# Layer norm's factor by Ln and Exp, new merge orders, and the key projection ahead of its bias

### What is the reference?

```python
def _L0_cond_ref(seq1, seq2, seq_len1, Wq, bq, Wk, bk, ...):
    key = jnp.concatenate([seq1 + b_prev, seq2 + b_self], 1)
    k = (key @ Wk + bk)...
    # masked softmax over the first input's keys and each token's own key
    return attn @ Wo + bo

def _layer(x, ...):
    x = x + local_attention(q, k, v) @ wo
    h = shift_token(x)
    mu = h.mean(-1, keepdims=True)
    var = h.var(-1, keepdims=True)
    h = (h - mu) / jnp.sqrt(var + 1e-05) * lg + lb
    a, g = jnp.split(h @ w1 + b1, 2, axis=-1)
    h = a * jax.nn.gelu(g, approximate=False)
    return x + h @ w2 + b2
```

### Which lines change?

Layer norm's factor becomes exp(-0.5 ln(variance + eps)), both on ScalarE, and the reciprocal goes. The tables are loaded by hand: one that holds both Ln and Exp, changed for Gelu's before the first Gelu of each layer and changed back after the last. All merge orders (cuts and letters) are drawn up anew. In the setup the first key projection waits for the permuted key weights alone, and the bias product comes after it; layer 0's weights are issued by ScalarE after its first copy, layer 1's by ScalarE once the first sequence's parts are placed; the key parts are placed before the key mask, and only the mask waits for the end of the setup. The second feed-forward product (down) is as before.

```diff
 ORDER = dict(
-    PE=((57, 24, 27, 1),
+    PE=((57, 24, 27, 1),
...
-    DVE=((56, 22, 27, 1),
+    DVE=((55, 21, 26, 1),
...
-    Activation=((56, 24, 26, 0),
+    Activation=((54, 24, 26, 0),
...
-    Pool=((57, 10, 22, 0),
+    Pool=((56, 8, 17, 0),
...
-            load(raw[:, :, D:2 * D], wk.rearrange("(k p) n -> p k n", p=P), key_loaded)
+            load(raw[:, :, D:2 * D], wk.rearrange("(k p) n -> p k n", p=P), wk_loaded)
...
+                place(cKT, "ck_placed", "key_high", 1, 0, seq, (0, 1, 5))
+                place(cKT, "ck_placed", "key_mid", 1, 1, seq, (2, 3))
+                if seq == 0:
+                    sp.wait_ge(setup_done, 1)
                 sp.dma_start(cKT[PACK - 1:PACK, :, :], key_mask[seq:seq + 1, :].rearrange("p (a t) -> p a t", a=1)
                              .broadcast_to([1, CH, N])).then_inc(S["ck_placed"], 16)
-                place(cKT, "ck_placed", "key_high", 1, 0, seq, (0, 1, 5))
-                place(cKT, "ck_placed", "key_mid", 1, 1, seq, (2, 3))
...
             sp.wait_ge(setup_pool, 14)
-            sp.wait_ge(setup_done, 1)
             place_parts(0)
             load_maxima(0)
-            load_layer(sp, 1)
             load_residual(0)
...
-            act.wait_ge(setup_pool, 10)
-            nc.scalar.activation(spare[:, 1, 2:3], ln_eps[:, :], ACT.Exp).then_inc(setup_act, 1)
-            act.wait_ge(key_loaded, 16 * KEY_LOADS)
-            load_layer(act, 0)
             def key_biased():
+                act.wait_ge(setup_pool, 10)
+                load_layer(act, 0)
                 act.wait_ge(setup_wide, 7)
...
+            def parts_placed():
+                act.wait_ge(S["ck_placed"], upto(0, "ck_placed", PER["ck_placed"]))
+                act.wait_ge(S["cq_placed"], upto(0, "cq_placed", PER["cq_placed"]))
+                load_layer(act, 1)
+
+            tables = {"Exp": "natural_log_exp_and_others", "Gelu": "gelu_and_others"}
+            def use(table):
+                nc.scalar.preload_act_table_set(tables[table])
+            use("Exp")
...
                 elif name == "variance":
                     act.wait_ge(SL[l]["variance"], upto(seq, "variance", 1))
-                    nc.scalar.activation(std_s, ps[:, N0 + 1, 0:N], ACT.Sqrt, bias=ln_eps[:, :]).then_inc(SL[l]["std"], 1)
+                    nc.scalar.activation(log_s, ps[:, N0 + 1, 0:N], ACT.Ln, bias=ln_eps[:, :]).then_inc(SL[l]["log"], 1)
+                    act.wait_ge(SL[l]["log"], upto(seq, "log", 1))
+                    nc.scalar.activation(rstd_s, log_s, ACT.Exp, scale=-0.5).then_inc(SL[l]["rstd"], 1)
                 elif name == "hidden":
                     f = t
...
+                    if f == 0:
+                        use("Gelu")
                     act.wait_ge(SL[l]["w1_out"], upto(seq, "w1_out", f + 1))
...
                         nc.scalar.activation(gate[0:HREST, f % 2, :], ps[GREST:LASTW, N0 + f % 2, 0:N], ACT.Gelu,
                                              bias=b1_s[GREST:LASTW, l, W1T - 1:W1T]).then_inc(SL[l]["gelu"], 1)
+                        use("Exp")
...
-            def key_bias_product():
+            def key_permuted():
+                pe.wait_ge(setup_wide, 2)
+            def other_products():
                 pe.wait_ge(setup_wide, 4)
                 bias_product(0, D, 0)
-            def other_products():
                 pe.wait_ge(setup_wide, 5)
...
             dve.wait_ge(setup_pool, 11)
-            dve.wait_ge(key_loaded, 16 * KEY_LOADS)
-            widen(0)
+            dve.wait_ge(wk_loaded, 16)
             permute(1)
             def key_side():
+                dve.wait_ge(key_loaded, 16 * KEY_LOADS)
+                widen(0)
                 dve.wait_ge(setup_b, 1)
...
                 elif name == "variance":
-                    dve.wait_ge(SL[l]["std"], upto(seq, "std", 1))
-                    V.reciprocal(rstd_s, std_s).then_inc(SL[l]["rstd"], 1)
                     dve.wait_ge(SL[l]["rstd"], upto(seq, "rstd", 1))
```

More of the change, by code:

```diff
@@ L125 @@
     PE=((57, 24, 27, 1),
-        "SSARASNSSASASARSARSAANARRNNSAANNAANAASAARASSSRANAAASASSSANSAASSAARSARAANARRASRNAASRASSARNARRNASSAASA"
-        "ARSSSAASSRASAANNSNNNSSNSSAASSARSAASSARSRNRARSRANSA"),
-    DVE=((56, 22, 27, 1),
-        "SRRRRAASASSASSASAANSARNARSRARNANSSNAAAAAASANNAASSSSAAAASAARASSSSAASNRRNARRRRARNAAAASSNASASAASAAAASAS"
-        "SSAASASRAANNSANNASNAARNSAARSSSSRSRSRSRSSNRNNAASNSS"),
-    Activation=((56, 24, 26, 0),
-        "NASASSAAARSASANSAAARNNRAAAASARSSANRAANSNNSAASAASSSRSSASASSASSAARNAARSNARAARNRAASRANARASASSAAARSASAAS"
-        "RSSRARSSANANNRNNRNSNSSSSNAAASSSSNAASAARASARSSRRRAS"),
-    Pool=((57, 10, 22, 0),
-        "RRSSSSRRRRSSRSSRRRRNNNAARRNARANNNSSSSRANSASSSAASASSRRRRNNAAAAAAASSSSASAASSSASSSSSSSSSSSSSSSSSSSSSARR"
-        "AAAAANNNRRNNAAAAAAARNNAAANNANANAAAAAAAAAAAAAAAAAAA"),
+        "NASRASAASSASSRANRSRSARASNASNARSASSANARAASNAASSSSNASAASSAANRAANARSARARSAARNAAARAANSAARRSASNRASSASANRN"
+        "SSSSNSAANNASSSSNRNARSSSASASANASASAARAASANRASRRARAS"),
+    DVE=((55, 21, 26, 1),
+        "RRRRASAAASSNAASASSSSASARSRANNRRSSSAAAANAASASSSNASSNAASAANAASSRRSAANARRRARRNSAAARRAANAAASAANSASSSAASN"
+        "ASAAAASAAAAAAANAASNNSASSSNSSNSRSRRRNSSSNRSRSNNRSSA"),
+    Activation=((54, 24, 26, 0),
+        "AANANAASASASARSASARSSANNRARARAAAAASSSAANSSSSSNNSSSSAASNARRRAAANARRARSSANSAAAARANAAARSANASAARSSNNAASS"
+        "SRSSNASNSNNNRRASSRSSNNRSAASSASSASAASASAAARASARSRRR"),
+    Pool=((56, 8, 17, 0),
+        "SSSRSRSSSSRRRRRSRNRSSSSRRNNSNANSSSSSNAANASNRAAASSSSRRRRSARANANRRAAAAARAAAAAAAARAAAARNRNNSNSSSSRSSSSS"
+        "SSSSSSSSSNSSSNNAAAASAAAANNANAAAAAAAAAANAAAAAAAAAAA"),
 )
@@ L140 @@
     PE=(
-        "AAAAAAAAAAAAAAAAAAAAAAAAAAAAAAAAAAAAAAAAAAAAAAAAAAAAAAAAAARARRAAARRSARARASAARRRRAARAAAAASAASAAAAAAAA"
-        "ASAAAAAAAAAAASSAAASAAAASSSSAAASAAAASSASSSSSSASSASANARAANAARSAARRRNRARRSANARARANARAANAANARAANSAAANASA"
-        "NASSSASAASAARASSSAASAAASASASSRAARRASARSSASAASRAASRASAAARASRARRASRNASA"),
+        "AAAAAAAAAAAAAAAAAAAAAAAAAAAAAAAAAAAAAAAAAAAAAAAAAAAAAAAAAARARRARARARRAASSAARRRRAAARAAAAASAAAAASSAAAA"
+        "AAASAASAAASAAAAAAASSSSASAAAASSASSAASAAAASSSASASASANARARARARRNARARAAANRSNNAARANNARANRAAANARAASAASAANA"
@@ L144 @@
+        "AAAAASAARAASRSARSASSARSARSAAASSAASAAASSSARSSSRSSAASSAAARASARARNSRARAS"),
     DVE=(
-        "AARARAAAAAAAAAAAAAAAAASAAAAAAAAAAAAAAAAAAAAAAAAAAAAAASAAAAAAAAAARAAARARRRARRARAAAAAAAARARSAAAAAAAAAA"
-        "AARAAAAASAASARASAAAAASASAAAAAASSASSSSSSSSASASAASSSASNAAAAAANRARRRRNASAAAARNNASARARRRARNAANAANAAASNAS"
-        "SRSSNAAASAASSAAAASAAASSSASASAAAAASAASASAAAASRSRRAAASSSRRRRARSAASNS"),
+        "SSAAAAAAAAAAAAAAAAAAAAAAAAAAAAAAAAAAAAAAARRAAAAAAAAAAAAAAAAAAAAARAAAARRRRARAARRAAARRRAAAAASAARAAAASA"
@@ L148 @@
+        "AAASASAAAAAAAASSSASSAAAAAAAAASSSSSSASSAAAAASASASAASSASNSAARAANRRAAARRANRARNARNRRRRNAAANNAAAAAAAASAAN"
+        "AAAAANAAAASSASSSSSAAAAASAAASAAAAASSSSSSSSSRSSSSSARRARARAARAAANR"),
     Activation=(
-        "AAAAAAAAAAAAAAAAAAAAAAAAAAAAAAAAAAAAAAAAAAAAAAAAAAAAAAAAAARAARRRRAAAARRARRRRAAAAAARAASAASSAAAAAAAAAA"
-        "AAAAAAAAAAAASASAASSAASAASSAASASAAASSSSSAASSSSASANASRAANRAAAAARSRRSRRNRRAAAAAAASANNANRRANRNANAAAASAAS"
-        "ASSNSAAAAASASASAASASRAASASSSSARARASAASSSRRASAAARSAAASARARSRAARARSR"),
+        "AAAAAAAAAAAAAAAAAAAAAAAAAAAAAAAAAAAAAAAAAAAAAAAAAAAAAAAAAARAARAARARRARRAARRAASAASARRAAARAAAAASAAAAAA"
@@ L152 @@
+        "SAAAASSASAAAASAASAAASSSAAASASSASSAASSAASAASAASASAARAAAAARSRRNNRARRARANAANARANNNSNRNNAAAARAAAARAAASAA"
+        "AAAASARAASSSAASRAASASSARARARSSAAAASSSSSASASSSSSRAAAAARRAARRRSSSR"),
     Pool=(
-        "RRASSAASAASASSASSSSSSSAAAASAAAAAAAAAAAAAAAAAAAAAAAAAAAAASAASAAAAARAAAAAARRRSSAAASSSSAAASSSSSSSSSASSS"
-        "SSASSASSSSSSSSAARRRRRAAAAAAAAAAAAAAAAAARAAAARAAAAAAAAAAAAANNANANNRNNNNANAAAAAAAAAAAAAAAAAARRRRAAAAAR"
-        "RAAAAAARRAAAAAAAAAAAAAAAAAAAAAAAAAAAAAAAAAAAAAAAA"),
+        "AASAAASAAAAASASRSSSSAAAAAASSSSSAAAASSSSAASAASASSSAAARSAAAASSSSASSAAAAAAAAAAASSSAAAAAAAAAAAAAAASSSSSR"
@@ L156 @@
+        "RRSRSSSAAAAAAARAAAAAAAAAAAAAAAAAAAAAARRRRRRAAAAAAAAAARAAAAAAAAAAAAAAANNNNAANNAARRRNRAAAAANNRNRAAAAAA"
+        "AAAAAAAAAAAAAAAAAAAAAAAAAAAAAAAAAAAAAAAAA"),
 )
@@ L159 @@
     PE=(
-        "SSRSSSSRSRSSRSRSNSSSSSSSRSSRNSNRSRRSNRNRNSNSNSNNRSSNSRSSSRRRNSNRSNNNNSNSRSSNSSSSSNSSRSRRNRSRSNSSSSSS"
-        "NSSSSSNSNNNNSSNNSSSSSSSNRNRSRRRNNRRSRNRNRRNRSNSNSSSSSSSSSNSSSSSSSSSNSSNNNNNNNNNNN"),
+        "NRSNSRSNSRSRNRSSSNNSRSSNNSSSNSSSSSSRSRSRRNRSRNSRSSRRNSNSSNNNRNSSSSRNSSNSSSRSSSSSNSSRRNRSRRNRSSSSNSNS"
+        "SNSSSNNSSNNSSSSNSSSSSSSNRNRNRRRNRRSRNRSRRNRSNSSNSSSNSSSSSSNSSSSSSSSNSSNNNNNNNNNNN"),
     DVE=(
-        "ASSSSSSSRSSSSSSSSSRRRSNSSRSSRSRRNRNRRRSNNNSNSRNRNRNSSSSSSRNRSRRRSNNSNSNSNNRSSSSSRSRSNNRSSNSSNSSSSSSS"
-        "RNRSSSSSNNNNSNNSSSSSSSSRRSNNSSNNRNNRRRRRNNRRNSSNRSSRSSSSSSSNSSNSSSSSSNSSSNNNNNNNNNNN"),
+        "RRRRASNSASSNSSSNSRNRSSNNRSSSRNSSSSRSRSSSSSRRRNSNNRNRSSSSNSRNSSRNNSNNSRSSSSNSSSSRSNRSSRRRSSSNRRSNNSRS"
+        "SSSNSSSNSRNNSNSSSNSRSSSSSSSSRSNNNSNRRRRNRNRRNRRNSSSSNNSSSSSSSSSNSSNSSSSNSSSNNNNNNNNNNNR"),
     Activation=(
```

(24 more changed lines are left out.)

### What does the profiler show before the change?

How to read it: one execution, slowest core, us unless ns; L and a number is a source line. 1 busy time by engine, 2 the same in 40 slices (tenths; PEclk the granted TensorE clock), 3 DMA queues, 4 the chain that set the end, 5 groups by cost and what they waited for, 6 DMA issues and landing times.

```text
span 3707.0 us, 58546 instructions
## 1 busy us (share of the span) xinstructions
PE 3590.9 (97%) x20454; PEld 2440.8 (66%) x20454; DVE 2667.5 (72%) x7188; ACT 2229.4 (60%) x5085; POOL 765.6 (21%) x882
## 2 busy tenths in 40 slices
PE   5899999999999999999999999999999999999987
PEld 3566666666666666666666666666666666666665
DVE  3577777777777777777777777777777777777654
ACT  1366666666665666665665665665665665665653
POOL 1122222212222212222112222112222212222101
PEclk7799999999999999999999999999999999999999
DMA  5111111101111100111100111100111101111000
GB/s 147 24 33 16 30 29 30 30 17 14 30 30 30 29 19 12 30 30 30 29 20 12 29 30 29 29 20 14 27 30 29 30 20 15 26 30 24 7 6 9
DMA packets 104609, 99.34 MB, mean 27 GB/s; under 512 B 15277, under 2 KB 103041, under 8 KB 104321
## 3 DMA queue, kind: packets, MB, share of 16 engines
q1 hardware_dynamic: 100888, 90.10, 14.2%
q10 hardware_dynamic: 3432, 5.50, 0.5%
HBM read 35.80 MB, written 8.39 MB: 12 GB/s over the span
## 4 chain that ended last, share of the span: by engine, by line
PE 91%; DVE 4%; ACT 2%; issue 1%; DMA 1%; POOL 0%; SPq 0%; ACTq 0%; DVEq 0%; POOLq 0%
PE ps L1081 15%; PE ps L981 12%; PE ps L1094 9%; PE ps L1057 6%; PE ps L995 6%; PE ps L1048 5%; PE ps L1028 5%; PE ps L1037 4%; PE ps L896 3%; PE ps L886 3%; PE ps L1015 3%; PE ps L839 3%; PE ps L868 3%; PE ps L849 3%; PE ps L921 2%; PE ps L831 2%
## 5 line engine op out<-in xcount | busy, mean ns | idle before, releaser
L613 POOL TENSOR_TENSOR inv<-ssq_f,minus_half 128x16 f32<-128x16 f32 x128 | 419.7, 3279 | 908.5 <-DVE ssq_f L1309 908.5
L1081 PE MATMUL ps<-feed_area,w_s 128*128 128x256 f32 x2560 | 592.2, 382 | 6.1 <-DVE feed_area L1373 5.2
L730 ACT ACTIVATE attn_area<-attn_area,f_nb,inv 128x128 f32<-128x128 f32 (+1 forms) x1024 | 546.4, 537 | 11.3 <-DVE f_nb L1337 9.9
L1081 PEld LDWEIGHTS ps<-feed_area,w_s 128*128 128x128 f32 x2560 | 480.9, 191 | 105.9 <-issue 29.3
L1246 DVE TENSOR_REDUCE c_mx<-ps 128x2 f32<-128x512 f32 x512 | 349.2, 688 | 159.1 <-PE ps L868 155.3
L683 ACT ACTIVATE cond_area<-ps 128x512 f32<-128x512 f32 x512 | 293.5, 594 | 199.8 <-PE ps L886 198.7
L752 ACT ACTIVATE feed_area<-ps,b_s 128x256 f32<-128x256 f32 x320 | 150.8, 472 | 392.0 <-PE ps L1081 360.8
L1094 PE MATMUL ps<-feed_area,w_s 128*128 128x256 f32 x1536 | 358.2, 383 | 10.5 <-DVE feed_area L1383 10.5
L1333 DVE CUSTOM_DVE_ANT_0 attn_area<-ps,cst 128x128 f32<-128x128 f32 (+1 forms) x1024 | 303.7, 352 | 74.7 <-issue 72.6
L451 DVE COPY attn_area<-ps 128x384 f32<-128x384 f32 x256 | 142.1, 555 | 270.7 <-PE ps L1037 270.7
L1094 PEld LDWEIGHTS ps<-feed_area,w_s 128*128 128x128 f32 x1536 | 283.3, 191 | 59.7 <-DVE feed_area L1383 23.1
(11 more groups left out here) (157 smaller groups left out, 6423.5 us busy)
## 6 DMA issues: line engine op xcount, KB each, us to landing
cond_area<-cond_area SPq DMA_DIRECT2D x384, 128.0 KB, 4.7
res_rows<-in_x SPq DMA_DIRECT2D x32, 256.0 KB, 2.8
out<-res_rows SPq DMA_DIRECT2D x32, 256.0 KB, 2.1
x_rows<-in_x SPq DMA_DIRECT2D x31, 256.0 KB, 2.8
f_rows<-in_fside_BxSxS SPq DMA_DIRECT2D x31, 256.0 KB, 3.2
cond_area<-cond_area SPq DMA_DIRECT2D x128, 6.0 KB
wqkv_s<-in_L_ffn_wqkv ACTq DMA_DIRECT2D x1, 1536.0 KB
wqkv_s<-in_L_ffn_wqkv SPq DMA_DIRECT2D x1, 1536.0 KB
```

Of the source, the lines that this page charges most:

```text
L613: nc.gpsimd.tensor_tensor(inv[:, l, t, :], ssq_f[:, l, t, :], minus_half[:, :], ALU.pow).then_inc(SL[l]["inv_norm"], 1)
L730: nc.scalar.activation(soft[:, h % SOFT, lo:hi], soft[:, h % SOFT, lo:hi], ACT.Exp, bias=f_nb[:, l, q, h:h + 1], scale=inv[:, l, q, h:h + ...
L1081: last = mm(ps[:, N0 + f % 2, c * N:(c + 1) * N], w1_s[:, l, k, lo:lo + P], hn[:, k, :], start=(k == 0), stop=(k == KD - 1))
```

### What were the times without the change?

| | |
|---|---|
| time, median of 3 runs | 3706.06 us (3704.27 to 3706.34) |
| profiled execution: its own time | 3709.22 us |
| profiled execution: span | 3707.0 us |
| mean granted TensorE clock | 0.984 |
| TensorE matmuls busy | 3590.9 us, 97% |
| VectorE busy | 2667.5 us, 72% |
| ScalarE busy | 2229.4 us, 60% |
| GpSimd busy | 765.6 us, 21% |
| ScalarE table loads | 252, of 1.283 us each |

### What was expected?

The prediction took TensorE to bound the kernel through most of its time, with latency counting in the tail. From 3706 us it took 5 for the head, 3 for the middle and 4 for the tail: 3694 us, range 3683 to 3708 us.

### Did it help?

The kernel now needs 1.0% less time.

The changed kernel takes 3666.76 us (median of 3 runs, 3663.79 to 3670.28) against 3706.06 us: the recorded ratio is 0.9898, with a 95% interval of 0.9884 to 0.9912 (the plain quotient of these two medians, 0.9894, lies inside it). It is 39 us faster, where 12 us were forecast, and lies under the forecast range.

The account below looks back on a forecast made before the run.

Parts of the forecast that it names:

- The middle, 3 us: 29 middle passes: TensorE busy 109.1 of 110 us, so only 0.3 to 0.6 us of waits each could return; counted 3 us.
- The reciprocal that goes and the table loads that are saved lie on VectorE and ScalarE, which have slack there: Layer norm in the middle passes: removing the reciprocal (1.75 us, 64 times) and table loads relieves only engines with slack.
- the slower case of 3720 us: Middle: softmax held back on ScalarE, TensorE 0.8 us more idle in 29 passes, 23 us less 9; slower by over 0.2%: 0.11.
- The setup, 5 us: Head: key product starts near 12 instead of 18.73 us; of 6 to 7 us, 5 kept for bias chain and contention.
- The tail, 4 us: Last 67 us: Ln and Exp shorten each layer norm chain about 1.2 us; three or four open chains give 4 us.

### Why the prediction had the direction right and the size wrong

The main cause of the outcome: the new merge orders together with the cheaper layer norm make each of the 28 middle passes 0.97 us shorter, 110.94 to 109.97 us, 27 us of the 39 us between the medians. Neither does it alone. The orders alone took the kernel to 3818.27 us (1.0309 of before), the factor alone to 3702.48 us (0.9993), both together with the old setup to 3664.59 us (0.9896). The forecast was 12 us in all: 3 for the middle, 5 for the setup, 4 for the tail.

**The middle, 3 us: the step that failed.** The forecast read TensorE as the limit, busy for 109.1 of 110 us, said that the change can give back "at most the waits inside that missing 0.9 us", put that at 0.3 to 0.6 us a pass, and counted 3 us. Two things are wrong in it. The sum does not follow from its own estimate: 0.3 to 0.6 us in 29 passes is 9 to 17 us, and no reason is given for less. And the estimate rests on a row that hides waits: it takes TensorE's busy time for what its work needs. The record of a matmul is longer (0.38 us for 256 columns) than the distance to the next one in a full stream (0.216 us), so short waits at the change of a step are covered by it. Of the 0.97 us that a pass gained, 0.36 us were shown as idle before, 10 us in 28 passes and within the estimate; the other 0.61 us, 17 us in 28 passes, lay under the records. Starts that came late add up to 7.11 us a pass before and 6.16 us after, some of which is inherent to a change of the product's shape. The Trainium skill, "Perfetto Trace Analysis", section "Identifying the Most-Contended Engine", says that the busy share of matmuls is no good measure of how near TensorE is to its limit, and names two others: the share of the peak arithmetic that is reached, and the weight loads' busy share. The trace agrees as to the direction: in 110 us the weight loads were busy for 74.30 us before and 75.24 us after, 1.3% more, with matmul busy time up by 0.3% and the rate of passes by 0.9%. How the late starts were closed is shown for the largest: a wait for VectorE between the two feed-forward products, of which 0.35 us a pass were shown, stayed with the factor alone (10.5 us in all) and went with the orders alone (0.3 us). The others are read from the two traces and were not closed one by one.

**"The reciprocal that goes and the table loads that are saved lie on VectorE and ScalarE, which have slack there", so they are worth nothing in the middle: right for the old orders, wrong for the new.** With the old orders the factor alone left a pass at 110.98 us. With the new orders, putting back the reciprocal alone made a pass 0.63 us longer (3691.90 us in all, 0.9955), Sqrt with its automatic loads but without the reciprocal 2.13 us longer (3724.47 us, 1.0046), and both 5.01 us longer. Slack in busy share is not slack in a fixed order: in the new order the layer norm's steps stand ahead of the key parts that TensorE needs next, and TensorE waited 2.0 us a pass there when both were put back. With Sqrt and its loads alone it waited most for VectorE's scaled softmax probabilities instead, 37.5 us over the whole span.

**"No Exp may stand between the first and the last Gelu of a layer", from which the slower case of 3720 us came: false.** The compiler adds loads beside the hand-written ones, 122 of them in the changed kernel, so Exp does stand there. With 251 loads against 252 the change did not save table loads at all; it took them out of layer norm's place. A danger of that kind was real but lay elsewhere: the same orders without the factor cost 116 us (3818.27 us against 3702.38 us of the kernel before beside it), with 375 loads.

**The setup, 5 us: a gain that no run shows.** The key product started 8.0 us earlier (forecast: 6 to 7), but the first scores only 2.1 us, and across the eight traces not clearly at all, since a wait for the placing DMAs ended TensorE's idle time as before (12.51 us of waiting instead of 10.40). With the old setup put back in the changed kernel the ratio was 0.9896 instead of 0.9898; with old orders and new factor ten runs with the new setup had a median of 3704.16 us and ten with the old setup 3702.48 us. The forecast had named contention of the placing with the weights and charged only 1 to 2 us for it. That the longer wait comes from this contention was not shown.

**The tail, 4 us: the chain is as forecast, its worth is open.** The chain from the variance product to the first feed-forward product fell from 4.29 to 2.85 us, by 1.44 us, where 1.2 us were forecast. From the 29th store to the last it is 8.1 us less (224.7 to 216.6 us), chains and the new order of the tail together; the shares were not told apart, and single executions differ there by over 4 us. The factor alone, over the whole kernel, measured 0.9993 with an interval that reaches 1.0002, so its share of the ends cannot be told from noise. By the medians the two ends together gave some 12 us where 9 were forecast; that they come near is partly luck, as the 5 us of the setup are not among them and the new orders of head and tail, to which the forecast gave nothing, were not run apart from those of the middle.

### What carries over to other kernels?

Where TensorE is near full by its busy row, compare the distances between its starts with the distance in a full stream, before saying that nothing is left: a row at 99% gave back 0.9% of the pass here. A count in one short window is too coarse for that (627 to 634 in 110 us of one kernel); from store to store it is exact. A cheaper form of a step can be worth nothing in one static order and 4% in another (3818.27 to 3664.59 us), so the two are to be timed together. A product that starts earlier in the setup need bring nothing where the next wait ends on a DMA: 8.0 us earlier here, and no measured gain.

### What did the runs show that was not expected?

Hand-written table loads did not stop the compiler's own: 129 by hand stood beside 122 automatic ones with the new orders, and beside none with the old orders. A table load took 1.283 us each time, and the next activation began right behind it (with the new orders alone: a load at 1995.08 us, 1.28 us long, and softmax's Exp at 1996.37 us). The Trainium skill, "ScalarE: Activation LUTs", section "What ACT_TABLE_LOAD costs", gives 1283 ns for the load, which the trace confirms, and about 1380 ns of drain on top for every switch to a different set. That did not appear: ScalarE's activation ahead of this load ended at 1995.06 us, 0.02 us before it, and in the trace of the changed kernel 248 of the loads have under 0.1 us of idle time on either side. There the measured cost of a switch is the 1.283 us.

The granted clock in the head changed with the setup. In the stretch from 26 to 45 us it was 0.79 before and 0.67 after, as these windows of the two kernels show. A share of 1.00 stands for the level of 2.4 GHz and 0.50 for 1.2 GHz, so TensorE was at the lower level for a longer part of the stretch after.

```profile
26.00:45.00 19.00, 7.77 (x30) 4.65 (x28) 7.12 (x17) 0.60 (x1) 3.02 (x3) 0.79 0.94 112
```

```profile
26.00:45.00 19.00, 5.77 (x27) 3.88 (x28) 5.22 (x10) 0.60 (x1) 2.37 (x2) 0.67 0.78 111
```

TensorE's work had been done earlier (busy 11.44 us of the 14 us from 12 to 26 us, where it was 7.98 us before), and the wait for the placing DMAs came behind it. All three traces with the new setup show 0.67 or 0.68 in this stretch, the five with the old setup 0.77 to 0.89. What this costs was not measured apart from the setup.
